# First attention: single-head exponentials on three banks, maxima on two pairs of banks

### What is the reference?

```python
scores = jnp.einsum('bqhd,bkhd->bhqk', q, k) * scale
causal = jnp.triu(jnp.ones((S, S), dtype=bool), k=1)
scores = jnp.where(causal, -jnp.inf, scores)
attn = jax.nn.softmax(scores, axis=-1)
out = jnp.einsum('bhqk,bkhd->bqhd', attn, v).reshape(B, S, H * Dh)
return out @ Wo.T
```

### What was edited?

The first attention takes the bank layout of the second: scores and turned maxima on banks 0 to 2 by turns with one exponential for each head, maxima on the pairs 3 and 4, 5 and 6, the product with the values on bank 7. The last 14 granules again use pairs of banks and one exponential for both heads. Reductions without a mask take both heads in one instruction; those with the mask stay one for each head and signal once for the pair. In PE's order, the granules with `j < 4` now have scores, then maxima; before, the ones with `half` 0 had maxima first. Projections and weights that use the banks ahead of and behind the attention are moved to fit.

```diff
-            return (0, 2, 3, 6, 1)[k - 15] if l == 0 and k >= 15 else 2 + k % 6
+            return (0, 1, 7, 2, 0)[k - 15] if l == 0 and k >= 15 else 2 + k % 6
...
+        LAST = [U * len(sched[l][0]) - (14, 18)[l] for l in range(2)]
...
+                def single(task):
+
+                    k = single_at[l][task]
                     if k >= 3:
-                        before = tasks[k - 3]
-                        if before[0] == "mx":
-                            pe.wait_ge(s[f"mx_reduced{l}"], before[1] * nch + before[2] + 1)
+                        before = single_tasks[l][k - 3]
+                        if before[0] == "s":
+                            pe.wait_ge(s[f"exp_done{l}"], 2 * before[1] + before[2] + 1)
                         else:
                             pe.wait_ge(s[f"nm_copied{l}"], before[1] + 1)
-                    return (4, 5, 7)[k % 3]
...
+                    k = (v * nch + n) // 2
+                    if k >= 2:
+                        pe.wait_ge(s[f"mx_reduced{l}"], k - 1)
                     for a in range(2):
-                        mm(PS[:, banks[a], 0:w], QT[64 * a:64 * a + 64, r, P * i:P * i + P],
-                           KT[64 * a:64 * a + 64, r, 512 * c:512 * c + w], start=True, stop=True).then_inc(s[f"mx_full{l}"], 1)
+                        last = mm(PS[:, 3 + 2 * (k % 2) + a, 0:w], QT[64 * a:64 * a + 64, r, P * i:P * i + P],
+                                  KT[64 * a:64 * a + 64, r, 512 * c:512 * c + w], start=True, stop=True)
+                    last.then_inc(s[f"mx_full{l}"], 1)
...
                def turn_maxima(v):
+                    if l == 0 and v == 0:
+
+                        pe.wait_ge(s["weights_copied"], 3)
+                        pe.wait_ge(s["mod_rows_copied"], 1)
...
                def first_weights():
-                    name, value = freed[0][3, "kr"]
-                    pe.wait_ge(s[name], value)
+                    free("qr")
                     pe.wait_ge(s["small_loaded"], NSMALL)
...
+                    free("k")
...
                     pe.wait_ge(s["masks_ready"], 1)
-                    for b in range(B):
-                        rows(0, b, 2 + b)
+                    free("kr")
+                    rows(0, 1, 2)
+                    free("v")
+                    rows(0, 0, 0)
...
-                        if l == 0 and not (both and half == 1):
+                        if not both:
                             maxima(q)
                         if g == 0:
                             pe.wait_ge(s[f"m_in_{u % 2}{l}"], 32 * (u // 2 + 1))
                         scores(u, g)
-                        if l == 1 and half == 0:
+                        if l == 0 and both:
+                            maxima(q)
+                            turns(q)
+                        elif both and half == 0:
...
                def exp(u, g):
-                    A(PB[:, 2 * (j % 2) + half, :, q0:512], PS[:, 2 * (n % 2):2 * (n % 2) + 2, q0:512], ACT.Exp, scale=scale)\
-                        .then_inc(s[f"exp_done{l}"], 1)
+                    for a in range(2):
+                        act.wait_ge(s[f"st_full{l}"], 2 * n + a + 1)
+                        A(PB[:, 2 * (j % 2) + half, a, q0:512], PS[:, single_at[l]["s", n, a] % 3, q0:512], ACT.Exp, scale=scale)\
+                            .then_inc(s[f"exp_done{l}"], 1)
...
                def reduce(v, n):
+                        for a in range(2):
+                            spill = 512 * (a + 2 * (i % 2))
+                            last = V.tensor_tensor_reduce(HXF[:, spill:spill + w], PS[:, bank + a, 0:w], CAUSAL[:, 512 - w:512], 1.0, -3e38,
+                                                          ALU.add, ALU.max, dst[:, v % 2, a, i:i + 1])
                     else:
-                        V.tensor_reduce(dst[:, v % 2, a, i:i + 1], PS[:, bank, 0:w], AX.X, ALU.max).then_inc(s[f"mx_reduced{l}"], 1)
+                        last = V.tensor_reduce(dst[:, v % 2, :, i], PS[:, bank:bank + 2, 0:w], AX.X, ALU.max)
+                    last.then_inc(s[f"mx_reduced{l}"], 1)
```

More of the change, by code:

```diff
@@ L320, in maxima_known, with exps @@
             return v - 1 if rest == 0 and 0 < v <= U else None
-        small_tasks = []
+        LAST = [U * len(sched[l][0]) - (14, 18)[l] for l in range(2)]
+        single_tasks, single_at = [], []
         for l in range(2):
[L324 to L328, removed]
+            ng, seq = len(sched[l][0]), []
+            for q in range(AHEAD[l]):
                 if maxima_known(ng, q) is not None:
                     seq += [("nm", maxima_known(ng, q))]
[L331 to L348, removed]
+            for n in range(LAST[l]):
+                seq += [("s", n, 0), ("s", n, 1)]
+                if maxima_known(ng, n + AHEAD[l]) is not None:
+                    seq += [("nm", maxima_known(ng, n + AHEAD[l]))]
+            single_tasks.append(seq)
+            single_at.append({t: k for k, t in enumerate(seq)})
+        def exps(l, n):
+            return 2 * min(n, LAST[l]) + max(0, n - LAST[l])
         block = ctx.enter_context(nc.Block())
@@ L559, in project @@
                     pe.wait_ge(s[f"hT_copied{l}"], g + 1)
-                    if k >= 6 and bank >= 2:
-                        name, value = freed[l][order[l][(12, 13, 10)[k - 16] if l == 0 and k >= 16 else k - 6]]
+                    if l == 0 and k == 19:
+                        name, value = freed[0][order[0][15]]
+                        pe.wait_ge(s[name], value)
+                    elif k >= 6 and bank >= 2:
+                        name, value = freed[l][order[l][(11, 12)[k - 17] if l == 0 and k >= 17 else k - 6]]
                         pe.wait_ge(s[name], value)
@@ L574, in project @@
                     last.then_inc(s[f"proj_psum{l}"], 1)
-                for k in (9, 11, 14) if l == 0 else range(len(order[1]) - 6, len(order[1])):
+                for k in (9, 10, 13, 14) if l == 0 else range(len(order[1]) - 6, len(order[1])):
                     name, value = freed[l][order[l][k]]
@@ L609, in max_pair @@
                     i, c, _, w = chunks[n]
[L610 to L619, removed]
+                    k = (v * nch + n) // 2
+                    if k >= 2:
+                        pe.wait_ge(s[f"mx_reduced{l}"], k - 1)
                     for a in range(2):
-                        mm(PS[:, banks[a], 0:w], QT[64 * a:64 * a + 64, r, P * i:P * i + P],
-                           KT[64 * a:64 * a + 64, r, 512 * c:512 * c + w], start=True, stop=True).then_inc(s[f"mx_full{l}"], 1)
+                        last = mm(PS[:, 3 + 2 * (k % 2) + a, 0:w], QT[64 * a:64 * a + 64, r, P * i:P * i + P],
+                                  KT[64 * a:64 * a + 64, r, 512 * c:512 * c + w], start=True, stop=True)
+                    last.then_inc(s[f"mx_full{l}"], 1)
                 def turn_maxima(v):
-                    bank = single(("nm", v)) if l else bank_of(("nm", v))
+                    bank = single(("nm", v))
+                    if l == 0 and v == 0:
+                        pe.wait_ge(s["weights_copied"], 3)
+                        pe.wait_ge(s["mod_rows_copied"], 1)
                     pe.wait_ge(s[f"nm_split{l}"], v + 1)
@@ L632, in scores @@
                     r, n = u % RING, u * ng + g
[L633 to L643, removed]
-                        banks = [single(("s", n, a)) for a in range(2)]
[L645 to L650, removed]
+                    both = n >= LAST[l]
+                    if n == LAST[l]:
+                        pe.wait_ge(s[f"mx_reduced{l}"], U * ng)
+                        pe.wait_ge(s[f"nm_copied{l}"], U)
+                    if both:
+                        pe.wait_ge(s[f"exp_done{l}"], exps(l, max(n - 1, LAST[l])))
+                        banks = [2 * (n % 2) + a for a in range(2)]
+                    else:
+                        banks = [single(("s", n, a)) for a in range(2)]
                     diag = l == 0 and j >= 4 * half
-                    last = [mm(PS[:, 2 * (n % 2) + a, q0:512], KT[64 * a:64 * a + 64, r, P * j:P * j + P],
+                    last = [mm(PS[:, banks[a], q0:512], KT[64 * a:64 * a + 64, r, P * j:P * j + P],
                                QT[64 * a:64 * a + 64, r, 512 * half + q0:512 * half + 512], start=True, stop=not diag) for a in range(2)]
@@ L655, in scores @@
                         for h in range(2):
-                            last = [mm(PS[:, 2 * (n % 2) + a, q0:q0 + P], ISB[64 * a:64 * a + 64, 0, h, :],
+                            last = [mm(PS[:, banks[a], q0:q0 + P], ISB[64 * a:64 * a + 64, 0, h, :],
                                        ISB[64 * a:64 * a + 64, 2, h, :], start=False, stop=h == 1) for a in range(2)]
+                    if not both:
+                        last[0].then_inc(s[f"st_full{l}"], 1)
                     last[1].then_inc(s[f"st_full{l}"], 1)
@@ L663, in values @@
                     known = u * ng + mine[-1][0] + 1
[L664 removed]
```

(107 more changed lines are left out.)

34 lines of the change are left out of this document (6 added, 28 removed).

### Where does the old version spend its time?

The page is one execution under the profiler, slowest core; times in us unless marked ns, Lnnn a source line. Parts: engine busy times, 40 slices in busy tenths (PEclk is TensorE's granted clock), DMA queues, the critical chain, the costliest instruction groups (busy, mean ns, idle before and its releaser), DMA issues.

```text
span 1341.8 us, 20414 instructions
## 1 busy us (share of the span) xinstructions
PE 1155.1 (86%) x6774; PEld 612.7 (46%) x6774; DVE 1059.7 (79%) x2048; ACT 872.2 (65%) x1558; POOL 293.5 (22%) x402
## 2 busy tenths in 40 slices
PE   6598888894888986858888888889998999999997
PEld 3222232232567752311111111113777777787876
DVE  7688888846889859399899999894887787777786
ACT  6366666663312222718888888887776787887885
POOL 5445100013001010320000000221133333333323
PEclk9699999997799988959999999999998999999999
DMA  5111111102000000010101111000102212121120
GB/s 155 40 29 36 36 33 35 31 7 65 1 0 0 0 1 0 14 37 19 29 21 32 23 27 27 23 6 6 64 1 75 53 33 64 33 44 52 32 72 24
DMA packets 61377, 42.92 MB, mean 32 GB/s; under 512 B 41079, under 2 KB 50426, under 8 KB 59098
## 3 DMA queue, kind: packets, MB, share of 16 engines
q1 hardware_dynamic: 61274, 41.63, 12.5%
HBM read 23.83 MB, written 1.18 MB: 19 GB/s over the span
## 4 chain that ended last, share of the span: by engine, by line
PE 54%; DVE 19%; ACT 13%; issue 10%; DMA 1%; SPq 1%; POOL 0%; DVEq 0%; ACTq 0%; POOLq 0%
PE PS L672 15%; PE PS L646 6%; ACT PB L1214 6%; PE PS L868 5%; PE PS L1002 4%; PE PS L1004 4%; PE PS L1003 4%; PE PS L621 4%; DVE HML L1926 3%; ACT HMH L1419 2%; ACT XH L1416 2%; DVE X L1739 2%; DVE NMA L1583 2%; PE PS L860 1%; PE PS L569 1%
## 5 line engine op out<-in xcount | busy, mean ns | idle before, releaser
L1214 ACT ACTIVATE PB<-PS 128x512 f32<-128x512 f32 x476 | 258.3, 594 | 50.5 <-PE PS L646 37.7
L1926 DVE TENSOR_TENSOR HML<-XH,HMH 128x512 fp32r<-128x512 f32 x256 | 198.6, 791 | 80.6 <-ACT HMH L1419 77.9
L672 PE MATMUL PS<-PB,VA 128*32 128x512 f32 (+3 forms) x1792 | 253.2, 563 | 0.0
L1416 ACT ACTIVATE XH<-PS,B 128x512 f32<-128x512 f32 x256 | 182.5, 713 | 40.0 <-PE PS L1004 38.2
L1219 ACT ACTIVATE PB<-PS 128x1024 f32<-128x1024 f32 (+1 forms) x192 | 149.7, 813 | 86.1 <-PE PS L656 84.6
L1419 ACT ACTIVATE HMH<-PS,B 128x512 fp32r<-128x512 f32 x256 | 183.9, 718 | 0.0
L1568 DVE TENSOR_REDUCE NMA<-PS 128x2 f32<-128x1024 f32 x128 | 156.9, 1225 | 31.7 <-PE PS L615 29.4
L1568 DVE TENSOR_REDUCE NMB<-PS 128x2 f32<-128x1024 f32 x128 | 155.7, 1216 | 0.0
L2276 POOL TENSOR_TENSOR hT<-hT,HX 128x512 f32<-128x512 f32 x64 | 96.7, 1510 | 268.8 <-DVE HX L1935 268.7
L1580 DVE CUSTOM_DVE_ANT_0 HX<-PS,CAUSAL 128x128 f32<-128x128 f32 (+3 forms) x256 | 115.5, 488 | 30.5 <-PE PS L621 28.5
L646 PE MATMUL PS<-QT,KT 64*128 64x512 bf16 x476 | 94.0, 387 | 48.3 <-ACT PB L1214 48.3
(11 more groups left out here) (299 smaller groups left out, 1818.9 us busy)
## 6 DMA issues: line engine op xcount, KB each, us to landing
PB<-chosen SPq DMA_DIRECT2D x16, 1024.0 KB, 4.8
KT<-KP SPq DMA_DIRECT2D x192, 32.0 KB, 2.0
QT<-QP SPq DMA_DIRECT2D x192, 32.0 KB, 2.0
hT<-OT SPq DMA_DIRECT2D x64, 32.0 KB
X<-in_L_attn_x SPq DMA_DIRECT2D x2, 512.0 KB, 5.0
CSV<-in_rope SPq DMA_DIRECT2D x1, 1024.0 KB, 7.6
QT<-ZERO SPq DMA_DIRECT2D x32, 32.0 KB, 2.0
QT<-NMT SPq DMA_DIRECT2D x64, 6.0 KB
```

The lines of the kernel that those rows point to most:

```text
L672: last = mm(PS[c0:c0 + 32, 6 + l, q0:512], VA[:, v0:v0 + 32], PB[:, 2 * (j % 2) + half, a, q0:512], start=j == 0, stop=j == (3 if l == 0 a ...
L1214: A(PB[:, 2 * (j % 2) + half, a, :], PS[:, single_at["s", n, a] % 3, :], ACT.Exp).then_inc(s["exp_done1"], 1)
L1416: A(HMF[:, f, :], PS[:, 2 + f, :], ACT.Gelu_apprx_tanh, bias=B1[:, e, f:f + 1])
L1926: V.tensor_tensor(HML[:, at, :], HMF[:, f, :], HMH[:, at, :].bitcast(F32), ALU.subtract).then_inc(s["g_lo"], 1)
```

### What were the times without the change?

| | before |
|---|---|
| median of 3 runs | 1336.45 us (1334.56 to 1337.89) |
| the profiled execution | 1343.55 us |
| its span in the profile | 1341.8 us |
| PE, DVE, ACT busy, share of the span | 86%, 79%, 65% |
| exponentials of the first attention | from 64.5 to 306 us of the span |
| exponentials of the second attention | from 598 to 934 us |

### What happened to the run time?

The kernel now needs 1.3% more time.

The changed kernel takes 1354.0 us (median of 4 runs, 1348.29 to 1362.38); the kernel before, on the same chip, 1335.5 us. The ratio is 1.0134, with a 95% interval of 1.0097 to 1.0172: slower by 1.3%, clear of noise. The profiled execution of the changed kernel is its slowest, 1362.38 us, with a mean granted clock of 0.941; its four executions lie in the order of their clocks (1348.29 us at 0.953, 1352.54 at 0.949, 1355.46 at 0.946).

A forecast was written before the change was run, and what follows sets the result against it. The prediction took the PE-DVE exchange as the bound, with PE's 13.2 us a unit as floor. 11 us over 16 units, plus about 2, less 1 to 2, made some 11 us: 1325 us, range 1311 to 1339.

The forecast's parts named there:

- PE and DVE hold each other up in the kernel before: First attention, 220 us: 512-wide maxima left PE idle 15.3 us behind DVE; DVE's reductions stood idle 19.0 us behind PE.
- Two pairs of banks remove most of that exchange: First attention's maxima: the next pair can be full while DVE reads this one, removing most PE-DVE waiting on the path.
- One merged reduction saves 0.15 us, 0.6 us a unit: DVE, first attention: one 1225 ns reduction replaces two of 686 ns, at most 0.15 us for each of four.
- The split adds 1.9 us a unit to ACT, which stays below PE: First attention: two 594 ns exponentials replace one of 1027 ns; ACT rises to about 11.7 us a unit, below PE.
- 14.3 us a unit: First attention: PE's 13.2 us at 91% gives 14.5; uneven widths and fewer PE waits weighed to 14.3, gaining 0.7 a unit.
- The shorter lead: First attention: PE needs the last granule's first exponential before its second score, a shorter lead than before; no size given.
- The gain: First attention: 0.7 us a unit, counted as 11 us over 16 units.
- The strongest way to the other side: First attention: in-order PE stalls behind ACT's longer chain on three score banks, delaying values and maxima; slower had chance 0.15.
- the prices beside it: First attention's 192 granules: 0.06 us each beyond the gain would cancel it; 0.1 us gives about 1344 us.
- The maxima made ahead gain 2 us, the first weights cost 1 to 2 us: Maxima made ahead, DVE busy 8.3 of 10 us, give about 2 us; waits around first weights take 1 to 2 back.

### Why was the prediction wrong?

**The main cause.** The first attention moved its scores from two pairs of PSUM banks to three single banks, because the maxima took two pairs. PE, which works in a fixed order, then needs the first head's exponential of the granule just before it may write the next scores; with two pairs it needed only those of two granules back. This distance is PE's lead over ACT. A unit is two heads, twelve granules; its time is the distance between two copies of its result at full clock. Added alone to the old kernel with split exponentials, such a wait ahead of the second head's score raised a unit from 15.08 to 15.85 us and the kernel by 1.6%; ahead of both scores, as the changed kernel has it, to about 16.4 us and by 2.7%. The changed kernel in the old order took 16.37 us a unit, and its order of scores and maxima gave 0.41 us of it back: 15.96 us. In one such unit PE waits 2.53 us for ACT, where it had waited 1.81 us for DVE, and is busy 0.16 us longer: 0.88 us more in all. Of the 22.1 us by which the stretch from the first to the last result grew in the profiled execution, 11.4 us are 13 such units, 1.6 us are waits in the last two intervals, and most of the rest is PE's work at a lower clock in some units and at the end. The Trainium skill, page "Perfetto Trace Analysis", section "Optimization Strategy", says that the same gap repeating on an engine can mean that PSUM has too few buffers for the next tile; the trace agrees, with 20 waits of up to 0.7 us on ACT in 60 us, in the same places of each unit.

Point by point:

- *PE and DVE hold each other up in the kernel before.* Right. With the maxima narrowed to 128 columns a unit fell from 15.08 to 13.97 us. Of the 19.0 us that DVE's 512-wide reductions stood idle, given as behind PE, the row puts 17.6 down to PE.
- *Two pairs of banks remove most of that exchange.* Right as to the wait, wrong as to the time. PE's waits for DVE went from 7.3 us in 60 us to none that the view lists. But merely putting the wait for ACT into the old kernel with split exponentials had already cut them to 2.4 or 1.6 us, as DVE can catch up while PE stands. With the lead short and the old order, two pairs and merged reductions moved a unit by 0.1 us or less (16.40 to 16.47 against 16.37 us); with the new order that was not tried.
- *One merged reduction saves 0.15 us, 0.6 us a unit.* Mis-sized. DVE's busy time of a unit fell from 12.38 to 12.16 us, 0.22. The single ones had overlapped: two of 686 ns in a row took 1.29 us in the timeline, not 1.37, and the merged one takes 1.23.
- *The split adds 1.9 us a unit to ACT, which stays below PE.* It did stay below, and was smaller: 9.83 to 11.00 us, for the same reason (two exponentials of 595 ns in a row take 1.09 us). The split alone, with the lead kept, changed nothing (ratio 1.0003). The Trainium skill, page "Perfetto Trace Analysis", section "Optimizing Scalar/DVE Operations", says that breaking up instructions may let work finish sooner where an engine that is not saturated makes others wait. No run here shows a gain from it: the split alone left the unit at 15.08 us.
- *14.3 us a unit, from PE's 13.2 us at the 91% that the busiest engine of the second attention reaches.* This is the step that failed; a unit took 15.96 us. The shorter lead was named in the prediction, but the sum gave it no price of its own. A share of busy time does not carry over to a stage where another engine is the fullest. What carries over better is the wait, and the profile of the kernel before had a price for it: in the second attention, which already worked with three banks, the score matmuls had stood idle 48.3 us behind ACT.

```profile
L646 PE MATMUL PS<-QT,KT 64*128 64x512 bf16 x476 | 94.0, 387 | 48.3 <-ACT PB L1214 48.3
```

Over its 238 granules in that form this is 0.2 us each. As an estimate from this row, that is 2.4 us for twelve granules, against 1.8 us of waits for DVE that the change could remove, and gives 15.7 us a unit, slower than 15.08. The measured wait is 2.53 us a unit. That the two agree so closely is in part luck, as most granules of the first attention are narrower than those of the second or have a mask. The gain was also counted over all 16 units, though the last 14 of the 192 granules keep pairs of banks.
- *The strongest way to the other side*, PE in order behind a longer ACT chain on three banks, is what happened, but a slower kernel got only 0.15 of the chance, and the prices beside it, 0.06 and 0.1 us a granule, came from no row. The waits for ACT took 0.21 us a granule. The chain's length alone cost nothing; it cost time once the lead was short. A short lead with one exponential for both heads was not tried.
- *The clock* was not in the prediction. In the profiled execution of the changed kernel four of the first 13 units ran at a mean clock of 0.90 and took 17.3 to 17.5 us instead of 15.96; that of the kernel before had none of them. Such units came only where PE waited behind the short lead: one of 13 with the wait ahead of the second head's score, five with the wait ahead of both, three in the changed kernel with the old order, none with the split alone, with the new order on the old banks or with narrow maxima. With one profile of each, this fits waits that bring the clock down, and does not show it; the fall in the last two units came at about 310 us, 6 us after PE's last wait for ACT. The four executions of the changed kernel lie in the order of their clocks, from 1348.3 us at 0.953 to 1362.4 at 0.941, but the kernel before spreads too (in the experiments 1335.1 us at 0.954 to 1344.7 at 0.945). The lead costs time without the clock: at nearly the same clock, 0.953 and 0.954, the changed kernel took 1348.3 us and the kernel before 1335.1 to 1335.8.
- *The maxima made ahead gain 2 us, the first weights cost 1 to 2 us*, so 0 to 1 us in all. Somewhat better: the first exponential started 4.2 us earlier (60.3 us against 64.5), and with the slower first unit the first result was copied 1.6 us earlier (81.40 against 83.05 us). The two terms were not told apart.

Left open: whether the changed kernel would gain from waiting for the first head's bank alone before the first score (in the old kernel's banks that place of the wait was worth about 0.6 us a unit), and why some units lose the clock and others with the same waits do not. Neither was tried.

### What carries over to other kernels?

Banks taken from one exchange shorten the lead of another: before moving a buffer, count for both sides how many tiles back the in-order engine has to look. Price the new wait in time for each tile, from the row of idle time of a stage that already works that way, and not by its share of busy time. Waits on one in-order engine hide one another, so a removed wait gives its time only if no other one stands behind it; a run that adds the new wait alone to the old kernel shows its price before anything is rebuilt. Where a stage repeats, read the period from one recurring instruction to the next, and read it where the clock is full: here it told 15.08 from 15.58, 15.85 and 15.96 us, where executions of one kernel spread over 10 us.

### What did the runs show of the hardware?

The clock gave way in a stretch where PE was still busy most of the time (3.39 of 5 us from 95 us on). Windows of the changed kernel:

```profile
90.00:95.00 5.00, 5.00 (x52) 1.67 (x44) 3.07 (x10) 2.93 (x9) 1.29 (x6) 1.00 0.01 2
95.00:100.00 5.00, 3.39 (x30) 0.94 (x28) 4.01 (x7) 4.42 (x9) 0.00 (x0) 0.87 0.23 50
100.00:105.00 5.00, 4.13 (x40) 1.06 (x32) 2.80 (x16) 2.28 (x7) 3.48 (x8) 0.79 0.22 49
105.00:110.00 5.00, 5.00 (x47) 1.46 (x45) 3.38 (x11) 3.19 (x7) 4.58 (x6) 1.00 0.02 5
...
115.00:120.00 5.00, 3.77 (x24) 0.90 (x24) 3.22 (x10) 2.79 (x7) 1.18 (x6) 0.66 0.24 53
```

A mean of 0.66 in 5 us is a mix of the full level, 2.4 GHz, and the half level, 1.2 GHz. The timeline of PE ahead of the first fall:

```profile
95.92 0.39 PE L624 MATMUL PS<-QT,KT 64*128 64x512 bf16 x2 [0.60 <-ACT PB L1187]
96.14 0.34 PE L597 MATMUL PS<-KT,QT 64*128 64x384 bf16 x2
96.41 0.41 PE L646 MATMUL PS<-PB,VA 128*32 128x128 f32 x4
97.13 0.34 PE L624 MATMUL PS<-QT,KT 64*128 64x384 bf16 x2 [0.31 <-ACT PB L1187]
97.30 0.29 PE L628 MATMUL PS<-ISB 64*128 64x128 bf16 x4
97.41 0.40 PE L597 MATMUL PS<-KT,QT 64*128 64x512 bf16 x2
98.50 0.45 PE L624 MATMUL PS<-QT,KT 64*128 64x512 bf16 x2 [0.69 <-ACT PB L1187]
98.71 0.67 PE L597 MATMUL PS<-KT,QT 64*128 64x512 bf16 x2
```

Three waits of 0.3 to 0.7 us with short matmuls between them, and from 98.5 us on the same matmuls run longer (0.39 us for a 512-wide maxima pair at 92.32 us, 0.67 at 98.71). Such a place comes in each unit, but only four of 13 units lost the clock. No wait of PE from 80 to 300 us was longer than 0.7 us. A later fall had no wait just ahead of it: from 306 to 310 us PE was busy all the time at full clock, from 310 to 312 us the clock was 0.58 and from 312 to 314 us 0.50, and PE had not waited for ACT since 303.8 us. The Trainium skill, page "TensorE: Matmul & The Clock Gate", section "A second HAM failure mode: psum-queue depth-cycling", describes a kernel whose many short idle times between groups of matmuls, as it cycles through PSUM banks, make the clock swing between its two levels; this trace fits that, at 1.3 to 1.5 us for each unit that it hit, though it does not show why nine units with the same waits kept the full clock.
